# Banded attention: the step of the highest band from a steep ReLU on ScalarE, joined by a fused minimum-and-add on VectorE

## What was changed

Three of the four step maps are still made by VectorE's compares. The fourth, that of the highest band, is made by ScalarE: ReLU(2^60 * x - 2^60 * edge), which is 0 below the edge and huge above it. VectorE adds the first pair of maps in an instruction of 1024 columns; the second pair is min(steep, 2.5) + map in one fused instruction of 1024 columns. A vector of 128 x 1 holds the bias of the ReLU, and one semaphore now counts compares and pair sums together.

```diff
-TERMS = ((0.1, ALU.is_ge, ALU.add, 0.5), (0.85, ALU.is_gt, ALU.mult, 2.5),
-         (0.25, ALU.is_ge, ALU.mult, 3.5), (0.95, ALU.is_gt, ALU.mult, 2.5))
+TERMS = ((0.1, ALU.is_ge, ALU.add, 0.5), (0.85, ALU.is_gt, ALU.mult, 2.5), (0.25, ALU.is_ge, ALU.mult, 3.5))
+STEEP = 2.0 ** 60
...
-        terms = m.sb("band_terms", [P, 2, 4, S], BF16)
+        terms = m.sb("band_terms", [P, 2, 3, S], BF16)
+        above = m.sb("above_band", [P, 2, S], BF16)
+        edge = m.sb("band_edge", [P, 1])
...
+            def top_band(b, i):
+                n = b * TB + i
+                act.wait_ge(s_x, n + 3)
+                act.wait_ge(s_band, 5 * n + 5)
+                act.activation(above[:, i % 2, :], x[:, i % 4, :], ACT.Relu, bias=edge[:, 0:1], scale=STEEP).then_inc(s_above, 1)
...
             for i in range(QK_LEAD):
                 scale(0, i)
+                if i < QK_LEAD - 1:
+                    top_band(0, i)
...
                     if ahead(last, i + QK_LEAD):
                         scale(b, i + QK_LEAD)
+                    if ahead(last, i + TERM_LEAD):
+                        top_band(b, i + TERM_LEAD)
...
             def pair_terms(b, i):
                 n = b * TB + i
-                dve.wait_ge(s_term, 4 * n + 4)
+                dve.wait_ge(s_band, 5 * n + 13)
                 dve.wait_ge(s_fac, n + 1)
-                dve.tensor_tensor(pairs[:, i % 2, :, :], terms[:, i % 2, 0:2, :], terms[:, i % 2, 2:4, :],
-                                  ALU.add).then_inc(s_pair, 1)
+                dve.tensor_tensor(pairs[:, i % 2, 0, :], terms[:, i % 2, 0, :], terms[:, i % 2, 1, :], ALU.add).then_inc(s_band, 1)
+                dve.wait_ge(s_above, n + 1)
+                dve.scalar_tensor_tensor(out=pairs[:, i % 2, 1, :], in0=above[:, i % 2, :], scalar=2.5, in1=terms[:, i % 2, 2, :],
+                                         op0=ALU.min, op1=ALU.add).then_inc(s_band, 1)
...
-            dve.sem_inc(s_s, 4)
-            dve.sem_inc(s_pair, 2)
+            dve.memset(edge[:, :], -STEEP * BAND[0.95]).then_inc(s_s, 4)
+            dve.sem_inc(s_band, 10)
```

More of the change, by code:

```diff
@@ L1325, in banded_attention @@
         s_x = m.sem("scores_scaled")
-        s_term = m.sem("band_terms_ready")
-        s_pair = m.sem("term_pairs_ready")
+        s_band = m.sem("band_terms_and_pairs")
+        s_above = m.sem("above_ready")
         s_fac = m.sem("factor_ready")
@@ L1463, in band_terms @@
                 dve.wait_ge(s_x, n + 3)
-                dve.wait_ge(s_pair, n + 1)
+                dve.wait_ge(s_band, 5 * n + 5)
                 for k, (p, compare, op, value) in enumerate(TERMS):
-                    dve.tensor_scalar(terms[:, i % 2, k, :], x[:, i % 4, :], BAND[p], value, compare, op).then_inc(s_term, 1)
+                    dve.tensor_scalar(terms[:, i % 2, k, :], x[:, i % 4, :], BAND[p], value, compare, op).then_inc(s_band, 1)
             def pair_terms(b, i):
                 n = b * TB + i
-                dve.wait_ge(s_term, 4 * n + 4)
+                dve.wait_ge(s_band, 5 * n + 13)
                 dve.wait_ge(s_fac, n + 1)
-                dve.tensor_tensor(pairs[:, i % 2, :, :], terms[:, i % 2, 0:2, :], terms[:, i % 2, 2:4, :],
-                                  ALU.add).then_inc(s_pair, 1)
+                dve.tensor_tensor(pairs[:, i % 2, 0, :], terms[:, i % 2, 0, :], terms[:, i % 2, 1, :], ALU.add).then_inc(s_band, 1)
+                dve.wait_ge(s_above, n + 1)
+                dve.scalar_tensor_tensor(out=pairs[:, i % 2, 1, :], in0=above[:, i % 2, :], scalar=2.5, in1=terms[:, i % 2, 2, :],
+                                         op0=ALU.min, op1=ALU.add).then_inc(s_band, 1)
             def factor_of(b, i):
                 n = b * TB + i
-                dve.wait_ge(s_pair, n + 3)
+                dve.wait_ge(s_band, 5 * n + 15)
                 dve.wait_ge(s_f, n + 3)
```

## The computation

```python
# third layer; x is (4, 1024, 128)
attn = jnp.einsum('bsd,btd->bst', q, k) * SCALE
xn = jax.nn.sigmoid(attn)
mult = jnp.where(xn > 0.95, 2.0, jnp.where(xn > 0.85, 1.5,
       jnp.where(xn < 0.1, 0.1, jnp.where(xn < 0.25, 0.3, 1.0))))
attn = jax.nn.softmax(attn * mult, axis=-1)
out = jnp.einsum('bst,btd->bsd', attn, v)
out = jnp.einsum('bsd,de->bse', out, W_proj) + b_proj
```

## Where the time went without the edit

| | us |
|---|---|
| median of 3 runs | 1393.02 (1391.95 to 1394.31) |
| the profiled execution | 1391.72 |
| its span | 1390.0 |
| banded attention's VectorE work, first to last band compare starts | 1036.8 to 1213.6 |
| VectorE, TensorE, ScalarE busy in 1060 to 1200 | 138.99, 118.06, 80.18 |
| granted TensorE clock in 1060 to 1200, share of full | 1.00 |
| one round (one tile) in this window, start to start | 5.67 |

### Its profile

The page is one execution under the profiler, slowest core; times in us unless marked ns, Lnnn a source line. Parts: engine busy times, 40 slices in busy tenths (PEclk is TensorE's granted clock), DMA queues, the critical chain, the costliest instruction groups (busy, mean ns, idle before and its releaser), DMA issues. The chain is left out here.

```text
span 1390.0 us, 22218 instructions
## 1 busy us (share of the span) xinstructions
PE 932.9 (67%) x5530; PEld 498.2 (36%) x5531; DVE 918.1 (66%) x2752; ACT 577.7 (42%) x909; POOL 270.3 (19%) x346
## 2 busy tenths in 40 slices
PE   6514788888898888889524109960577888724890
PEld 3300122222222322222114108960335655523780
DVE  6614778868887888887077404437719999977227
ACT  2310155655665666666501004530344555522451
POOL 3430022212222222222124460017000000012001
PEclk9765599999999999999955558985787999975995
DMA  9321001111111111100270211222031000000002
GB/s 219 117 120 67 1 30 58 57 57 44 57 56 54 48 55 51 51 21 26 64 230 1 89 47 54 59 58 51 1 117 34 14 11 11 2 3 1 0 1 61
DMA packets 50322, 72.83 MB, mean 52 GB/s; under 512 B 7340, under 2 KB 35628, under 8 KB 47276
## 3 DMA queue, kind: packets, MB, share of 16 engines
q1 hardware_dynamic: 48172, 67.44, 14.7%
q0 software_dynamic: 2048, 4.20, 1.0%
HBM read 41.08 MB, written 24.38 MB: 47 GB/s over the span
## 5 line engine op out<-in xcount | busy, mean ns | idle before, releaser
L589 ACT ACTIVATE p_probs<-p_st 128x1024 f32<-128x1024 f32 (+3 forms) x384 | 301.1, 812 | 192.9 <-PE p_st L474 183.5
L489 PE MATMUL p_sq<-k_operands,q_operands 96*128 96x512 bf16 (+3 forms) x768 | 247.5, 352 | 94.8 <-DVEq L565 46.5
L556 DVE TENSOR_REDUCE p_half_max<-p_sq 128x1 f32<-128x512 f32 x256 | 170.1, 685 | 59.7 <-PE p_sq L489 59.7
L474 PE MATMUL p_st<-q_operands,k_operands 128*128 128x512 bf16 (+3 forms) x768 | 190.5, 332 | 23.0 <-ACT p_negmax L595 11.3
L489 PEld LDWEIGHTS p_sq<-k_operands,q_operands 96*128 96x128 bf16 x768 | 74.3, 98 | 334.9 <-DVE p_rowmax L561 196.7
L561 DVE CUSTOM_DVE_ANT_0 p_sq<-p_sq,tri,p_half_max 128x256 f32<-128x256 f32 (+3 forms) x256 | 143.1, 559 | 64.3 <-DVE p_rowmax L561 33.7
L512 PE MATMUL p_o_ps<-p_probs,v_with_ones 128*32 128x512 f32 (+3 forms) x1536 | 165.9, 505 | 0.4 <-POOL p_probs L652 0.3
L561 DVE CUSTOM_DVE_ANT_0 p_sq<-p_sq,tri 128x128 f32<-128x128 f32 (+3 forms) x256 | 127.7, 499 | 26.2 <-PE p_sq L489 24.4
L652 POOL TENSOR_SCALAR_AFFINE_SELECT p_probs<-p_probs 128x512 f32<-128x512 f32 x128 | 81.4, 636 | 219.8 <-ACT p_probs L589 216.0
L1466 DVE TENSOR_SCALAR p_band_terms<-p_x 128x1024 bf16<-128x1024 f32 x128 | 80.1, 698 | 30.0 <-ACT p_x L1424 30.0
L1117 ACT ACTIVATE p_hT<-p_h_ps,ln_b 128x128 f32<-128x128 f32 x160 | 45.7, 369 | 108.7 <-PE p_h_ps L1077 108.7
(11 more groups left out here) (197 smaller groups left out, 1410.4 us busy)
## 6 DMA issues: line engine op xcount, KB each, us to landing
q_operands<-q_parts SPq DMA_DIRECT2D x48, 192.0 KB
k_operands<-k_parts SPq DMA_DIRECT2D x48, 192.0 KB
heads_out<-p_o_sb SPq DMA_DIRECT2D x32, 256.0 KB, 2.4
w_all<-in_w SPq DMA_DIRECT2D x2, 2048.0 KB, 16.0
f_w<-in_f_w SPq DMA_DIRECT2D x2, 2048.0 KB, 10.0
q_parts<-p_split SPq DMA_DIRECT2D x4, 768.0 KB, 9.0
k_parts<-p_split SPq DMA_DIRECT2D x4, 768.0 KB, 9.9
sorted_in<-p_zeros SPq DMA_DIRECT2D x1, 2560.0 KB, 10.5
```

The lines of the kernel that those rows point to most:

```text
L474: mm = pe.matmul(st[hp][:, h, 0:w], K4[:, g, 2 * hp + h, kb * P:(kb + 1) * P], Q4[:, g, 2 * hp + h, q0:q0 + w], start=True, stop=True)
L489: pe.matmul(sq[(4 * ms + j) % 3][:, 0:w], Q4[0:96, g, ms // 3, qb * P:(qb + 1) * P], K4[0:96, g, ms // 3, k0:k0 + w], start=True, stop=Tru ...
L556: dve.tensor_reduce(part, bank[:, 0:w], AX.X, ALU.max).then_inc(s_max, 1)
L589: act.activation(PT[:, s % 3, 2 * hp:2 * hp + 2, 0:w], st[hp][:, :, 0:w], ACT.Exp, scale=SCALE).then_inc(s_exp, 1)
```

## Timing with the edit

New time over old: 1.002, so close to no change.

The changed kernel took 1395.59 us (median of 20 runs, 1392.64 to 1398.58) against 1392.67 us for the kernel before in 20 runs of its own: ratio 1.002, 95% interval 1.0012 to 1.0027. That is 2.9 us slower, inside the predicted range and near its centre. The profiled execution took 1392.84 us.

What follows compares the result with a forecast made beforehand. VectorE was taken to bound the banded stage. Per tile, -0.60 - 1.14 + 0.60 + 1.18 = +0.04 us, +1.3 us for 32 tiles, with ScalarE's added work hidden, gave 1394.5 us, range 1389 to 1402.

Steps and rivals of the forecast that it cites:

- a change within 0.2%: Whole kernel: time stays within 0.2% of before, chance 0.55, against faster 0.13 and slower 0.32.
- the 1.3 us that the sum named: Banded stage, VectorE: removed and added work nets +0.04 us a tile, +1.3 us for 32 tiles.
- VectorE is the limit, so a tile costs the sum of its start-to-start times: Banded stage: VectorE is busy 138.99 of 140 us, so its start-to-start times set each of 32 tiles.
- The moved work is given back by the fused operation: VectorE, per tile: removed 0.60 us compare and 1.14 us pair-add; added 0.60 us half-width add and 1.18 us fused operation.
- The fused operation's size, 1.18 us: VectorE, per tile: fused minimum-and-add over 1024 columns takes about 1.28 us, 1.18 us start to start.
- ScalarE has the room, and its step (the ReLU of the highest band) comes just in time: ScalarE gains about 1.06 us a 5.67 us round; step there near 1124.5, VectorE at the fused operation near 1124.65.
- No wait expected.: VectorE before the fused operation: despite a narrow margin, it does not wait for ScalarE's step.
- the price set for missing it: VectorE before the fused operation: a missed margin adds some tenths a tile, up to 1400 us.
- nothing there starves it: The 140 us window inside the banded stage: VectorE, busy 138.99 us, is not starved.
- The way to the other side: Fused operation, all data in bf16, at the add's doubled rate: 0.60 us, saving 0.54 us a tile, ending at 1376 us.

## Looking back

### Why the prediction was right, and which step in it missed

The measured 1395.59 us lies 1.1 us above the forecast 1394.5, inside the range of 1389 to 1402, and the direction (a little slower) was right; most of the chance stood on a change within 0.2%, and the measured one is 0.2%. That it came so near is in part luck: of the 1.3 us that the sum named almost nothing was there, and what was measured came mostly from a place where the prediction expected no cost. The main cause of the slowdown is one wait of VectorE, 3.50 us long, in the first round of the loop, for work that stood late in ScalarE's list.

- **VectorE is the limit, so a tile costs the sum of its start-to-start times.** Right. The round of one tile was 5.67 us before and after. When the fused operation was replaced by a plain add (the minimum left out) the round fell to 5.13 us and the kernel to 1379.09 us. In the kernel before, with its four compares kept and only its pair-add split into an add and a fused operation, the round rose to 6.27 us and the kernel to 1410.32 us.
- **The moved work is given back by the fused operation.** Right in the mechanism, and this is why the change gains nothing: taking one compare of four off VectorE saves 0.60 us a tile, but a bf16 add of 2048 columns (1.14 us) becomes a bf16 add of 1024 (0.60 us) and a fused minimum-and-add of 1024 (1.14 us). The fused operation goes through its columns at half the plain add's rate, 1228 ns against 696 ns for the same 1024 bf16 columns. The Trainium skill (VectorE: DVE Perf Modes, section "The perf-mode tier table (the rule you actually need)") states that each operation is capped at the fastest mode for which a program exists; the 1228 ns against 696 ns agree with a fused operation that has only the slow one.
- **The fused operation's size, 1.18 us.** 0.04 us too large. It was scaled up from a small fused operation of 128 columns that reads PSUM (0.35 us) with 1.04 ns a column, a rate that no row gives: the two lengths, 0.35 us for 128 columns and 1228 ns for 1024, make it 0.98. Measured were 1.14 us start to start. The net of a steady round is therefore 0.00 us and not +0.04, and the predicted +1.3 us was not there.
- **ScalarE has the room, and its step (the ReLU of the highest band) comes just in time.** Right for the steady rounds: the ReLU took 1.14 us and was ready 0.30 us before VectorE came to it, where the prediction's numbers gave 0.15. The Trainium skill (ScalarE: Activation LUTs, section "What ACT_TABLE_LOAD costs") states 280 ns + 0.833 ns a column for an activation with a bias vector, 1133 ns by that estimate; the trace has 1135.
- **"No wait expected."** This is the step that failed, and it holds the main cause of the slowdown. The margin was read from a steady round alone, and the price set for missing it was some tenths of a microsecond in every tile, not one long wait. In the first round of the loop VectorE waited once for 3.50 us before the fused operation, because ScalarE's step of tile 4, whose input had been there for 14 us, stood in ScalarE's list behind a PSUM copy that was itself waiting 4.53 us for TensorE, an exponential and a scaling. The kernel before had waits of 0.85 and 0.16 us at that place. They are the whole 1.01 us in which VectorE stood idle in the 140 us window that the prediction read as "nothing there starves it". From the compares of tile 4 to those of tile 5 the growth is 2.4 us (6.88 to 9.27), which is also the growth of the whole stage (190.6 to 193.0 us). TensorE ran at half its clock ahead of that copy (granted 0.50 from 1048 to 1056 us): three groups of matmuls took 3.6 us more than such groups took at the full clock just behind, so by estimate the place in ScalarE's list would have cost next to nothing at the full clock. No run tested that; moving the step took the wait away with the clock still at half. With all the operations kept and that step issued one round sooner the wait was gone and the kernel took 1393.46 us, ratio to before 1.0005 (0.9995 to 1.0015), where the change as made has 1.002 (1.0012 to 1.0027). With the plain add in place of the fused operation the same move of the step brought 1379.09 down to 1375.79 us, 4 runs of each.
- **The way to the other side**, a fused operation at the doubled rate and 1376 us, was priced well: the run with the plain add in its place, the minimum left out, and no wait for the step took 1375.79 us. Its condition is not met: the fused operation on bf16 data takes 1.14 us and not 0.60.

The profiled execution shows only 1.1 us more than before, mostly since it reached the stage 1.0 us sooner; the 2.9 us between the medians of 20 runs each are 0.5 more than the 2.4 of the two traces. Where this half microsecond comes from stays open: the length of the entry wait hangs on TensorE's pace ahead of it, which differed between executions (below).

### What to carry to other kernels

Before work is moved off the limiting engine, add up start-to-start times of what replaces it at the rate that each operation really gets: a fused operation that saves an instruction can cost as much as the two that it replaces when the plain ones run at twice its rate. A margin read in a steady round says nothing of the first round after a prologue; go through the in-order list of the engine that gets the new work and ask, for the first tile that the loop handles, what stands ahead of it. If its input is ready early, issue it early: here one line in the prologue and one lead changed took the slowdown out, as far as the runs can tell (1.0005, interval 0.9995 to 1.0015).

### What the runs showed of the hardware

The granted clock of TensorE at the entry of the stage differs from execution to execution, with the same work. Windows view, 1042 to 1048 us, of before and then of after:

```profile
1042.00:1048.00 6.00, 2.51 (x3) 1.17 (x4) 6.00 (x11) 0.43 (x1) 0.00 (x0) 0.63 0.50 176
```

```profile
1042.00:1048.00 6.00, 2.67 (x4) 0.68 (x4) 6.00 (x11) 1.99 (x3) 0.00 (x0) 0.81 0.37 110
```

The clock is the third figure from the end, 0.63 and 0.81 of full. TensorE had stood still for some 4 us until a load of queries landed, and its clock fell from full to half (2.4 to 1.2 GHz) in this stretch, from 0.94 and 1.00 in the 6 us before to 0.50 in the 8 us behind, and later in the second execution. The same four matmuls for the scores of tile 4 took 3.78 us in the first and 2.67 us in the second. The chain to the entry wait begins with them, so by an estimate from these two lengths the wait of the changed kernel can vary by 1.1 us; only one execution of it was profiled.

The same happens at the end. In the kernel with ScalarE's step issued one round early, the clock fell (0.81 granted from 1212 to 1220 us) while the values of one of the last tiles were multiplied (timeline; the same 16 matmuls of the tile before took 2.02 us, at the full clock), and VectorE waited for them:

```profile
1216.53 3.43 PE L1399 MATMUL p_y_ps<-VP,p_pT 128*128 128x128 f32 x16 [2.73 <-DVE Y L1516]
...
1220.00 0.16 DVE L1512 RECIPROCAL p_inv<-p_total 128x1 f32<-128x1 f32 x1 [1.24 <-PE p_y_ps L1399]
```

In the changed kernel a like dip (3.60 us for these 16 matmuls) met the values of the tile ahead of that one, and in the kernel before too (3.37 us); in these two VectorE did not wait for it.
